# Expert blocks taken alternately from two halves of the block list, routing cut into pieces, and the first loads of an eight-core program reordered

### What is the reference?

```python
def _delta_rule(q, k, v, beta):              # H = 4 heads, Dk = Dv = 256
    def step(S, inp):
        q_t, k_t, v_t, b_t = inp
        pred = jnp.einsum('bhk,bhkv->bhv', k_t, S)
        err = (v_t - pred) * b_t[..., None]
        S = S + jnp.einsum('bhk,bhv->bhkv', k_t, err)
        o_t = jnp.einsum('bhk,bhkv->bhv', q_t, S)
        return (S, o_t)
# layer 0 attention
q = _l2norm(split(x @ Wq, Dk)); k = _l2norm(split(x @ Wk, Dk)); v = split(x @ Wv, Dv)
beta = jax.nn.sigmoid(x @ Wbeta)
o = _delta_rule(q, k, v, beta)
o = o * jax.lax.rsqrt(jnp.mean(o * o, axis=-1, keepdims=True) + RMS_EPS) * g_norm
x = _layernorm(x + o @ Wo)
# layer 0 ffn: 8 experts, top 2, and a shared expert of inner width 2048
scores = jax.nn.softmax(xt @ gate_w.T, axis=-1)
top_vals, idx = jax.lax.top_k(scores, 2)
xs = xt[:, None, :] * weights[:, :, None]
for e in range(8):
    mask = (idx == e)
    h = jax.nn.silu(jnp.einsum('tkd,hd->tkh', xs, w1[e]) + b1[e])
    x2 = jnp.einsum('tkh,dh->tkd', h, w2[e]) + b2[e]
    x3 = jnp.einsum('tkd,hd->tkh', xs, w3[e]) + b3[e]
    y = y + jnp.sum(x2 * x3 * mask[:, :, None], axis=1)
z = jax.nn.silu(xt @ sw1.T) * (xt @ sw2.T) @ sw3.T
x = _layernorm(x + y + z)
# layer 1: causal attention (16 heads of 64) and a gated ffn, each with a layernorm behind it
```

### Which lines change?

- Start: the constants and four input chunks (two of them in the buffers of `a.r`) are issued ahead of the four attention weights, which wait for them. Only six chunks are treated before the first iteration, not eight, and iteration i loads chunk i + 8, not i + 10.
- The zero rows are stored three blocks in an iteration from iteration 0 on, not all at once ahead of the input chunk of the first iteration.
- The first three of the six shared expert matrices are loaded in the last iterations of the attention, into the room of its weights that are no longer read; the other three follow behind the routing tables.
- The routing on VectorE is a generator: its first piece ends with the one-hot sums, the others run one after each of the shared expert's first steps. Token scatters start at step 8 and come every third step; the residual tiles are loaded ahead.
- Blocks are taken alternately from the first half (0 to 19, buffer 0) and from the second (20 to 38, buffer 1) of the sorted list. A gather moves nothing where the block before it in its half has the same expert. The bias gather stands ahead of that of w2.

```diff
+HALF = (NB + 1) // 2
...
+    a.xf += [r[:].rearrange("p (n t) -> p n t", n=ND) for r in a.r]
...
-    return i + 10 if i + 10 < NT else None
+    return i + 8 if i + 8 < NT else None
+
+
+def x_home(ch):
+
+    return ch if ch in (2, 3) else ch % 2
+
+
+def x_last(ch):
+
+    return ch - 4 if ch in (4, 5) else ch - 2
...
-        if ch >= 2:
-            c.sig("l0_x_cast").wait_ge(y, ch - 2)
-            c.sig("l0_beta_full").wait_ge(y, ch - 2)
-        c.sig(f"ld_xf{ch % 2}").then_inc(
-            y.dma_start(out=a.xf[ch % 2][:], in_=xin[:, :, ch * 128:(ch + 1) * 128]), ch, by=16)
+        if ch >= 4:
+            c.sig("l0_x_cast").wait_ge(y, x_last(ch))
+            c.sig("l0_beta_full").wait_ge(y, x_last(ch))
...
-    for ch in range(1, 8):
+    for ch in range(1, 6):
         load_x(ch)
-    for b in range(NB):
-        c.sig("z_rows").then_inc(y.dma_start(out=k.xs[b * 128:(b + 1) * 128, :], in_=c.inp["c_zero"]), "all", by=16)
...
+            for b in range(3 * i, min(3 * i + 3, NB)):
+                c.sig("z_rows").then_inc(y.dma_start(out=k.xs[b * 128:(b + 1) * 128, :], in_=c.inp["c_zero"]), "all", by=16)
...
-    for ch in range(8):
-        cast_x(ch)
+    cast_x(0)
+    cast_x(1)
+
+    c.sig("ld_const").wait_ge(g, "all")
+    c.sig("ld_xf2").wait_ge(g, 2)
+    c.sig("ld_xf3").wait_ge(g, 3)
+    for slot, nm in ((a.wq, "dwq"), (a.wk, "dwk"), (a.wv, "dwv"), (a.wo, "dwo")):
+        c.sig("ld_" + nm).then_inc(g.dma_start(out=slot[:], in_=c.inp[nm]), 0, by=16)
+    cast_x(2)
+    cast_x(3)
+    for ch in range(4):
         rootbeta(ch)
     for n in range(8):
         square_q(0, n)
+    for ch in range(4, 6):
+        cast_x(ch)
+        rootbeta(ch)
...
+    for ch in range(4, 6):
+        cast_x(ch)
+        rootbeta(ch)
     for i in iters():
         if i + 2 < NT:
             k_scale(i + 2)
@@ -478,24 +499,36 @@
             cast_w(2 * i)
             cast_w(2 * i + 1)
 
+        if i == 12:
+            c.sig("l0_q_full").wait_ge(g, 3, 7)
+            load_shared(c, k, g, "sw1T", 0)
+        if i == NT - 2:
+            c.sig("l0_k_full").wait_ge(g, NT - 1, 1)
+            load_shared(c, k, g, "sw2T", 0)
+            c.sig("l0_v_full").wait_ge(g, NT - 1, 1)
+            load_shared(c, k, g, "sw1T", 1)
...
     c.sig("ld_const").wait_ge(t, "all")
-    for ch in range(8):
+    for ch in range(4):
         beta(ch)
     c.sig("ld_dwq").wait_ge(t, 0)
     c.sig("l0_x_cast").wait_ge(t, 3)
-    c.sig("l0_b_sig").wait_ge(t, 7)
+    c.sig("l0_b_sig").wait_ge(t, 3)
     c.sig("l0_ones").wait_ge(t, 0)
     for n in range(8):
         if n >= 2:
             c.sig("l0_q_evac").wait_ge(t, 0, n - 2)
-        if n >= 3:
-            c.sig("l0_qn").wait_ge(t, 0, (n - 3) // 2)
+        if n >= 3 and n % 2 == 1:
+            q_norm2(0, n // 2 - 1)
+            c.sig("l0_qn").wait_ge(t, 0, n // 2 - 1)
         q_proj(0, n)
-        if n % 2 == 1:
-            q_norm2(0, n // 2)
+    q_norm2(0, 3)
+    for ch in range(4, 6):
+        beta(ch)
 
...
+def block(b):
+
+    return b // 2 if b % 2 == 0 else HALF + b // 2
+
+
 def scatter_tile(g, n):
 
-    return g * 4 + n // 4 if n % 4 == 2 else None
+    t, off = divmod(g * 16 + n - 8, 3)
+    return t if off == 0 and 0 <= t < NT else None
 
 
 def l0f_sp(c, k, y):
...
+    def load_xa(t):
+        if t >= 2:
+            c.sig("m_xs1").wait_ge(y, t - 2)
+            c.sig("m_xs2").wait_ge(y, t - 2)
+        c.sig(f"ld_xa{t % 2}").then_inc(y.dma_start(out=m.xa[t % 2][:], in_=k.x1[t * 128:(t + 1) * 128, :]), t, by=16)
+
+    def load_xz(t):
+        if t >= 2:
+            c.sig(f"st_z{t % 2}").wait_ge(y, t - 2)
+        c.sig(f"ld_xz{t % 2}").then_inc(y.dma_start(out=m.xz[t % 2][:], in_=k.x1[t * 128:(t + 1) * 128, :]), t, by=16)
+
+    for t in range(2):
+        load_xa(t)
+        load_xz(t)
+    for g, n in shared_order():
+        t = scatter_tile(g, n)
+        if t is not None and t + 2 < NT:
+            load_xa(t + 2)
+        if n == 15:
+            for t in range(4 * g, 4 * g + 4):
+                store_z(c, k, y, t)
+                if 1 <= t < NT - 1:
+                    load_xz(t + 1)
...
-    c.sig(f"ld_xg{b % 3}").then_inc(y.dma_start(out=k.m.xg[b % 3][:], in_=k.xs[b * 128:(b + 1) * 128, :]), b, by=16)
+    c.sig(f"ld_xg{b % 3}").then_inc(y.dma_start(out=k.m.xg[b % 3][:], in_=k.xs[block(b) * 128:(block(b) + 1) * 128, :]), b, by=16)
+
+
+def load_shared(c, k, g, nm, ih):
+    m = k.m
+    buf = {"sw1T": (m.w1[0], m.w3[0]), "sw2T": (m.w1[1], m.w3[1]), "sw3T": (m.w2[0], m.w2[1])}[nm][ih]
+    c.sig(f"ld_{nm}{ih}").then_inc(g.dma_start(out=buf[:], in_=c.inp[nm][ih * 128:(ih + 1) * 128, :]), 0, by=16)
 
 
 def l0f_pool(c, k, g):
     m = k.m
     m.lim_slot, m.lim_w, m.lim_b = g.to_reg(NB * 128 - 1), g.to_reg(NE * 128 - 1), g.to_reg(NE - 1)
-    for n, (buf, nm, ih) in enumerate(((m.w1[0], "sw1T", 0), (m.w1[1], "sw2T", 0), (m.w3[0], "sw1T", 1),
-                                       (m.w3[1], "sw2T", 1), (m.w2[0], "sw3T", 0), (m.w2[1], "sw3T", 1))):
-        c.sig(f"ld_{nm}{ih}").then_inc(g.dma_start(out=buf[:], in_=c.inp[nm][ih * 128:(ih + 1) * 128, :]), 0, by=16)
+    c.sig("ld_mix").wait_ge(g, "all")
+    for nm, ih in (("sw2T", 1), ("sw3T", 0), ("sw3T", 1)):
+        load_shared(c, k, g, nm, ih)
...
         gather_w(c, k, g, "w1", b + 2)
         gather_w(c, k, g, "w3", b + 2)
+        gather_bias(c, k, g, b + 2)
         gather_w(c, k, g, "w2", b + 2)
-        gather_bias(c, k, g, b + 2)
...
-    i = g.indirect_dma_start(buf[:], None, src, bass.IndirectOffsetOnAxis(ap=m.widx[:, b:b + 1], axis=0),
+    i = g.indirect_dma_start(buf[:], None, src, bass.IndirectOffsetOnAxis(ap=m.widx[:, block(b):block(b) + 1], axis=0),
...
+            if s == 1:
+                count_rows()
...
     c.sig("m_oh").then_inc(v.tensor_tensor(m.ohb[:], m.oh1[:], m.oh2[:], ALU.add), 0)
+    yield
     c.sig("m_cnt").wait_ge(v, 0)
...
+        if t % 8 == 7:
+            yield
...
-    done(v.tensor_tensor(m.same[:, 2:NB], m.eb[:, 2:NB], m.eb[:, 0:NB - 2], ALU.is_equal), "same")
-    done(v.memset(m.same[:, 0:2], 0.0), "same0")
+    done(v.tensor_tensor(m.same[:, 1:NB], m.eb[:, 1:NB], m.eb[:, 0:NB - 1], ALU.is_equal), "same")
+    for first in (0, HALF):
+        done(v.memset(m.same[:, first:first + 1], 0.0), ("first", first))
...
-    route_dve(c, k, v)
+    route = route_dve(c, k, v)
+    next(route)
     for g, n in shared_order():
         c.sig("m_up").wait_ge(v, g, n)
         c.sig("m_silu").wait_ge(v, g, n)
         if g > 0:
             c.sig("m_z").wait_ge(v, g * 4 - 1, 1)
         c.sig("m_zh").then_inc(v.tensor_tensor(m.zh[n][:], k.ps[2 + n % 2][:], m.g[n % 4][:], ALU.mult), g, n)
+        if g == 0 and n >= 1:
+            next(route, None)
```

More of the change, by code:

```diff
@@ L348, in load_x @@
     def load_x(ch):
-        if ch >= 2:
-            c.sig("l0_x_cast").wait_ge(y, ch - 2)
-            c.sig("l0_beta_full").wait_ge(y, ch - 2)
-        c.sig(f"ld_xf{ch % 2}").then_inc(
-            y.dma_start(out=a.xf[ch % 2][:], in_=xin[:, :, ch * 128:(ch + 1) * 128]), ch, by=16)
+        if ch >= 4:
+            c.sig("l0_x_cast").wait_ge(y, x_last(ch))
+            c.sig("l0_beta_full").wait_ge(y, x_last(ch))
+        c.sig(f"ld_xf{x_home(ch)}").then_inc(
+            y.dma_start(out=a.xf[x_home(ch)][:], in_=xin[:, :, ch * 128:(ch + 1) * 128]), ch, by=16)
     load_x(0)
@@ L377, in l0a_pool @@
     a = k.a
-    for slot, nm in ((a.wq, "dwq"), (a.wk, "dwk"), (a.wv, "dwv"), (a.wo, "dwo")):
-        c.sig("ld_" + nm).then_inc(g.dma_start(out=slot[:], in_=c.inp[nm]), 0, by=16)
     def cast_x(ch):
-        c.sig(f"ld_xf{ch % 2}").wait_ge(g, ch)
-        c.sig("l0_x_cast").then_inc(g.tensor_copy(k.xball[:, :, ch * 128:(ch + 1) * 128], a.xf[ch % 2][:]), ch)
+        c.sig(f"ld_xf{x_home(ch)}").wait_ge(g, ch)
+        c.sig("l0_x_cast").then_inc(g.tensor_copy(k.xball[:, :, ch * 128:(ch + 1) * 128], a.xf[x_home(ch)][:]), ch)
     def square_q(gr, n):
@@ L486, in beta @@
     def beta(ch):
-        c.sig(f"ld_xf{ch % 2}").wait_ge(t, ch)
+        c.sig(f"ld_xf{x_home(ch)}").wait_ge(t, ch)
         if ch > 0:
             c.sig("l0_b_sig").wait_ge(t, ch - 1)
-        if ch >= 8:
-            i = ch - 10
+        if ch == 4:
+            c.sig("l0_q_evac").wait_ge(t, 0, 7)
+            c.sig("l0_qn").wait_ge(t, 0, 3)
+        if ch >= 6:
+            i = ch - 8
             if 0 <= i - 1 < NT:
@@ L497, in beta @@
         for d in range(ND):
-            ins = t.matmul(G[1][:, 0:4], a.xf[ch % 2][:, d, :], a.bslot[:, d * 4:(d + 1) * 4], start=d == 0, stop=d == ND - 1)
+            ins = t.matmul(G[1][:, 0:4], a.xf[x_home(ch)][:, d, :], a.bslot[:, d * 4:(d + 1) * 4], start=d == 0, stop=d == ND - 1)
         c.sig("l0_beta_full").then_inc(ins, ch)
@@ L520, in transposes_x1 @@
             elif half == 1:
-                c.sig("l0_b_sig").wait_ge(t, 11)
+                c.sig("l0_b_sig").wait_ge(t, x_chunk(1))
             for n in range(4):
@@ L542, in kv_proj @@
```

(13 more changed lines are left out.)

### Where does the old version spend its time?

The page is one execution under the profiler, slowest core; times in us unless marked ns, Lnnn a source line. Parts: engine busy times, 40 slices in busy tenths (PEclk is TensorE's granted clock), DMA queues, the critical chain, the costliest instruction groups (busy, mean ns, idle before and its releaser), DMA issues.

```text
span 3169.7 us, 35780 instructions; the slowest of 8 cores (3085.3 to 3169.7 us)
## 1 busy us (share of the span) xinstructions
PE 2188.3 (69%) x11570; PEld 1089.7 (34%) x11570; DVE 1113.2 (35%) x1946; ACT 843.1 (27%) x1285; POOL 576.1 (18%) x777
## 2 busy tenths in 40 slices
PE   2575887777709999577677668043858769585787
PEld 2353555454504444233333334011313223122343
DVE  0043444444403222132233224134644544223666
ACT  0132333333201111021112112001224456393222
POOL 1221222211100100122222212122221121000122
PEclk9797888887759999798888889576978889798899
DMA  8827998895192222768776871722031120602111
GB/s 150 157 48 93 134 133 114 120 121 80 47 165 82 98 107 100 255 191 279 266 236 218 274 248 54 166 81 87 21 114 47 48 93 1 133 1 101 53 54 53
DMA packets 100884, 382.03 MB, mean 121 GB/s; under 512 B 32370, under 2 KB 49522, under 8 KB 88178
## 3 DMA queue, kind: packets, MB, share of 16 engines
q0 software_dynamic: 34000, 237.04, 34.7%
q1 hardware_dynamic: 66706, 142.72, 14.6%
HBM read 575.56 MB, written 131.33 MB: 223 GB/s over the span
## 4 chain that ended last, share of the span: by engine, by line
PE 48%; DMA 20%; DVE 11%; issue 7%; ACT 4%; another core or an unknown queue 4%; POOL 3%; SPq 1%; POOLq 1%; DVEq 0%; ACTq 0%
DMA m_bias<-b,m_bidx 8%; PE psm L1162 6%; PE psm L555 4%; DMA a_yb<-ys,slot 4%; PE psx L1162 4%; PE psm L1131 3%; PE psm L1123 3%; PE psx L1143 3%; PE psx L1636 3%; DMA d_xf<-xin 3%; PE psr L1598 3%; PE psm L679 2%; PE psm L1621 2%; DMA x<-a_ya 2%
## 5 line engine op out<-in xcount | busy, mean ns | idle before, releaser
L1674 ACT ACTIVATE a_p<-psm,a_negb 128x1024 bf16<-128x1024 f32 (+1 forms) x320 | 299.9, 986 | 286.4 <-PE psm L1621 284.0
L1162 PE MATMUL psm<-m_w,m_xT 128*128 128x512 bf16 x1248 | 277.9, 380 | 6.2 <-DMA m_w<-w3b,m_widx 4.8
L1636 PE MATMUL psx<-a_p,a_v 128*65 128x512 bf16 (+3 forms) x640 | 185.9, 374 | 97.5 <-DVE a_p L1759 52.6
L1162 PE MATMUL psx<-m_w,m_hT 128*128 128x512 bf16 x624 | 157.8, 411 | 36.5 <-ACT m_hT L1229 36.5
L1162 PEld LDWEIGHTS psm<-m_w,m_xT 128*128 128x128 bf16 x1248 | 121.9, 98 | 155.8 <-issue 10.7
L1225 ACT ACTIVATE m_h<-m_hb 128x512 bf16<-128x512 f32 x78 | 48.6, 630 | 441.9 <-DVE m_hb L1338 440.5
L1338 DVE TENSOR_TENSOR m_hb<-psm,m_bias 128x512 f32<-128x512 f32 x78 | 52.5, 689 | 237.3 <-DMA m_bias<-b,m_bidx 206.8
L1621 PE MATMUL psm<-a_qt,a_kt 64*128 64x512 bf16 (+3 forms) x640 | 120.3, 371 | 20.6 <-ACT a_p L1674 17.7
L782 ACT CAST d_PT<-psm 128x512 bf16<-128x512 f32 x96 | 57.0, 594 | 270.4 <-PE psm L589 270.4
L1131 PE MATMUL psm<-xb,m_w 128*128 128x512 bf16 x512 | 123.2, 384 | 4.8 <-DVE m_zh L1313 4.8
L1143 PE MATMUL psx<-m_w,m_zh 128*128 128x512 bf16 x512 | 113.2, 383 | 16.8 <-DVE m_xz L1327 12.5
(11 more groups left out here) (264 smaller groups left out, 3976.3 us busy)
## 6 DMA issues: line engine op xcount, KB each, us to landing
ys<-m_yt SPq DMA_DIRECT2D x39, 512.0 KB
w1b<-w1T POOLq DMA_DIRECT2D x8, 2048.0 KB, 29.8
w3b<-w3T POOLq DMA_DIRECT2D x8, 2048.0 KB, 30.4
w2b<-w2T POOLq DMA_DIRECT2D x8, 2048.0 KB, 30.1
xs<-c_zero SPq DMA_DIRECT2D x39, 256.0 KB, 23.0
m_xg<-xs SPq DMA_DIRECT2D x39, 256.0 KB
d_xf<-xin SPq DMA_DIRECT2D x16, 512.0 KB, 5.4
d_xtk<-xtok SPq DMA_DIRECT2D x16, 512.0 KB, 4.6
```

The lines of the kernel that those rows point to most:

```text
L1162: i = t.matmul(bank[half][:], xT[:, d, :], w[:, d * D + half * 512:d * D + half * 512 + 512], start=d == 0, stop=d == ND - 1)
L1636: i = t.matmul(k.psx[hi][0:65, c0:512], q.V65[kb][:, h * 65:h * 65 + 65], q.P[s % 4][:, hi, c0:512], start=kb == 0, stop=kb == 4 * qc + 3)
L1674: i = s.activation(q.P[n % 4][:, :, c0:512], k.sp[n % 2][:, :, c0:512], AF.Exp, bias=q.negb[qc % 2][:, hp:hp + 1], scale=0.125)
```

### How long did it take before?

| | |
|---|---|
| median of 3 runs | 3172.25 us (3156.31 to 3315.94) |
| profiled execution, its own time | 3171.41 us |
| its span on the slowest core (core 2) | 3169.7 us (the cores: 3085.3 to 3169.7) |
| TensorE matmul busy | 2188.3 us, 69% |
| VectorE, ScalarE, GpSimd busy | 1113.2, 843.1, 576.1 us |
| chain that ended last: PE, DMA, DVE | 48%, 20%, 11% |
| largest line of that chain | DMA m_bias<-b,m_bidx, 8% |
| mean granted TensorE clock | 0.842 |

### What did the forecast say?

The prediction took the kernel to wait on DMA in three places, layer 0 elsewhere bound by TensorE and short dependencies. Gains of 67 + 62 + 10 + 125 = 264 us gave 2908 us, range 2850 to 2985.

### Faster or slower?

New time over old: 0.937, so faster.

The changed kernel took 2971.35 us in the median against 3193.78 us for the kernel before on the same chips: a ratio of 0.937, with a 95% interval from 0.927 to 0.947. The ratio goes by the fast executions alone; both medians also hold executions in a slower state, in which the cores of one die, or of both, show a lower granted clock. The profiled execution took 2967.96 us by itself, and its slowest core (core 3) spanned 2966.4 us, 203 us less than the slowest core before.

A forecast was written before the change was run, and what follows sets the result against it.

The forecast's parts named there:

- the price of the zero rows in the attention: Layer 0 attention: zero rows, about 60 us of DMA work, share a stretch with DMA share 0.86; 15 us given back.
- the expert blocks: Expert stage: seven stops of 22.8 us, 160 us, fall to about 5 us each, 35 in all; gain 125 us.
- the gap between attention and shared expert: Ahead of the shared expert: TensorE's 72.4 us wait for the routing falls to about 10 us; gain 62 us.
- the projection: Start: query projection begins near 35 us in place of about 85, less two beta steps moved behind it; gain 40 us.
- the wait behind the zero stores: Start, at 111 us: TensorE's 42 us wait for a chunk behind the zero stores goes; gain 42 us.
- The shared expert: Shared expert stage: earlier scatters and residual loads may give another 10 us.
- The rival: Attention: input chunk late in eight first iterations, some 36 us each, 288 us; whole about 3255 us; chance of slower 0.01.
- Its other half: Expert blocks: changes in both halves coincide on the slowest core, which keeps another 60 us of the gain.

### Why was the prediction too fast, and what held?

The prediction forecast 264 us less than the 3172 of before, 2908 us, with a range from 2850 to 2985. The measured median of 2971.35 us lies near the upper end of that range: about 200 us came. Half of what is missing lies in one term, the price of the zero rows in the attention.

**The main cause of the gain** is the expert blocks: in the mean of the cores this stage went from 630.0 to 515.7 us, 114 us. With the blocks put back into the order of the list it took 623.2 us; with only the bias gather put back behind that of w2 it took 521.6. Taken from two halves, the blocks load 58 MB by GpSimd's queue in place of 113 MB. The forecast was 125 us: 160 us of waits before (seven changes of expert of 22.8 us each, read on the slowest core) less 35 that stay. Counted as the stage's time beyond 39 blocks of 12.48 us, the waits were 143 us in the mean of the cores before and 29 after (160 and 41 on the slowest core of each). So this step was right in its mechanism; it is 11 us too high in the mean mainly because the slowest core had stood for all. On core 3 the seven changes cost 40 us, 5.7 each where 5 were forecast: five changes by themselves cost 1.7 to 5.8 us, and the two that fell on neighbouring blocks 18.8 together; there GpSimd's queue moved 15.49 MB (1560 to 1625 us) and not the 7.87 of one change.

**The second gain** is the gap between attention and shared expert: from 101.2 to 34.7 us, 66.5 us, forecast 62. The wait for the routing fell from 72.4 to 6.2 us on the slowest cores. The routing pieces behind the first cost the shared expert nothing that the profile shows: TensorE's waits for m_zh, the tile that VectorE makes in each step, came to 9.2 us before and 4.7 after on the slowest cores. No run separates the cut of the routing from the earlier load of three of the shared expert's matrices.

**The step that failed** is the price of the zero rows in the attention. The prediction knew that their stores, about 60 us of DMA work by its estimate, would share the stretch from 200 to 700 us in which the DMA engines were already busy for 0.86 of the time, and gave back 15 us for it; iterations 0 to 15 took 55 us longer, 693.7 against 638.6. GpSimd's wait for input chunks from 155 to 900 us rose by just as much, from 52.5 to 107.3 us in the mean of the cores:

```profile
POOL xb L383 <- DMA d_xf<-xin: 60.5, 2, 35.9
```

```profile
POOL xb L392 <- DMA d_xf<-xin: 104.3, 3, 40.3
```

The first line is core 3 before, the second after (total, times, longest).

A rate was the wrong way to price it. The time isn't lost evenly, as it would be if the DMA engines were only fuller. On core 3 iterations 1, 3 and 4, in which a chunk is late, take 70.3, 67.3 and 66.1 us, 48 us more than the same three before (66.1, 45.1 and 44.7); the other nine of iterations 1 to 12 have zero stores too and take 41 to 49 us, 13 more in all, two of them with a late store of x1. In iteration 4 the DMA engines are busy for only 0.69 of the time. So a late chunk isn't late by its share of the bytes but by what is left of one or two casts: it lands 28 to 48 us after its issue. Charging the whole 60 us of DMA work would have come near the 55 lost, but by luck. The granted clock of the stretch from 200 to 700 us fell too, from 0.82 to 0.77, but it is low where TensorE waits (0.71 in iteration 4 and 0.88 in iteration 8, which has zero stores and no late chunk).

The packets show why a chunk is late. SyncE's issues at one such place, core 3 after the change (start us, us):

```profile
307.80 0.33 SPq L379 DMA_DIRECT2D d_xtk<-xtok  x1
308.18 3.42 SPq L381 DMA_DIRECT2D xs<-c_zero  x3
311.69 0.51 SPq L385 DMA_DIRECT2D x<-d_r  x1
312.36 0.39 SPq L365 DMA_DIRECT2D d_xf<-xin  x1
```

and two lines of GpSimd's, which issues two casts right behind:

```profile
313.85 0.62 POOL L450 DMA_DIRECT2D w1b<-w1T  x1
314.48 0.51 POOL L450 DMA_DIRECT2D w3b<-w3T  x1
```

Packets that start in each us from 308 on, by size, in the records of that core (4 KB: xtk and x1; 16 KB: zero rows; 512 B: the chunk, 1024 in all; 32 KB: a cast), the last column the mean of each us from 322 to 352:

```
us        308 309 310 311 312 313 314 315 316 317 318 319 320 321  322-352
4 KB        2  26  45  33  19   3   0   0  39  70  19   0   0   0   0
16 KB       0   0   0   1  11  12  12  11   1   0   0   0   0   0   0
512 B       0   0   0   0   0   0   0   0   0  42 215 202 116  71   3.7
32 KB       0   0   0   0   0   0   0   0   0   0   0   3   4   7   3.2
```

The packets come in the order of the issues: those of the zero rows start until 316 us, the chunk's only from 317 on, and those of the casts from 319 on, before the chunk is through. From there packets of the two kinds start in about equal numbers, 3.7 of 512 B to 3.2 of 32 KB in a us, though one takes 0.03 us and the other 4.5, as they would if the two queues took turns. Only as the casts end, from 355 to 358 us, do the last 249 come, and the chunk lands 46 us after its issue. Elsewhere, as at 200 us, the chunk was issued with a cast already under way, with the same end.

Before the change, on core 2 at the same place, the chunk's 1024 packets start from 321 to 324 us, and the first cast packet at 325.8: it was in time by under 2 us, with its last packet 5.6 us after its issue. The margin isn't a sharp edge: in the run with the 39 issues kept at 2 KB each, some chunks had up to 562 of their 1024 packets left when the first cast packet started, and were still through within 9 us of their issue.

That the bytes of the zero rows among the casts are the cause, and neither the earlier start nor SyncE's issue time, four runs support. With the zero stores moved behind the casts iterations 0 to 15 took 634.3 us; with that, and the 39 issues kept in their place with 2 KB each, 620.1 us; with the stores ahead of SyncE's wait but still among the casts 686.5 us; with all of them ahead of iteration 0, as before the change, 649.6 us. In the first three iteration 0 came as early as with the change, at 142, 138 and 142 us, so the earlier start alone doesn't make the waits.

**Smaller terms.** Iteration 0 came 63 us earlier, where 82 were forecast (40 for the projection, 42 for the wait behind the zero stores). The query projection began at 34.8 us, as forecast (35); but TensorE then waits 14.5 us on core 3 for a chunk that was issued at 17.5 us, among the loads of the four weights, which the sum left out. It is the same pattern: from 23 to 69 us about ten packets of 512 B start in each us beside about ten of 16 KB, and only as the weights end, from 70 to 74 us, do some 1500 come. The shared expert was to gain 10 us and lost 4: on core 3 a residual tile still comes late, the longest such piece of its chain being

```profile
1212.97 17.64 DMA m_xz<-x
```

The sum in the mean of the cores is 62.9 - 55.1 + 66.5 - 4.0 + 114.3 = 184.6 us where 264 were forecast. Of the 79 us that are missing 40 are the zero rows (55 lost for 15), 19 the start, 14 the shared expert and 11 the expert blocks; the gap ahead of the shared expert gave 4 more than forecast. Layer 1, whose code is unchanged, took 10.7 us less; why was not examined.

**The rival** that the prediction named, input chunks late in each of eight iterations, was the right mechanism, priced at 288 us where 55 came: one to two such waits on a core before, four to seven after, some of them for stores of x1. Its other half, that changes of expert coincide in both halves of the list on the slowest core, happened too, once, for 18.8 us in place of the 60 named.

What stays open is what the whole gains when the zero stores are moved behind the casts. Iterations 0 to 15 are then 59 us shorter, 22 us of that come back at the end of the attention, and the median, 2960.64 us, is 11 us lower with overlapping intervals; the slowest core of each run decides the metric, and which core meets one wait more varies. So these runs show the cost of the zero rows in the stage, not a better kernel beyond its uncertainty.

### What carries over to other kernels?

Here a small load that shared DMA engines with large casting transfers was either through within some 10 us or late by most of the transfer (28 to 48 us). Before putting anything more into the small load's queue, look at how many of its packets start ahead of the large transfer's first one, and not at the mean DMA share. When blocks sorted by key go round two weight buffers, take them from two halves of the list: each key is loaded about once, and the changes of the two buffers mostly fall apart in time; where two coincided here they cost 18.8 us together, and 1.7 to 5.8 where one stood by itself. Read a gain stage by stage on all cores, since here the same change won 63 us ahead of iteration 0 and lost 55 behind it, which a total hides.

### What did the runs show of the hardware?

A 512 KB input chunk landed in a median of 5.4 us before, and after the change in 28 to 48 us where it met casts; the casts beside it move in packet records of 32 KB, 4.5 to 4.7 us each in the median of a core, the chunk in records of 512 B of 0.03 us. A store of 256 KB of zero rows from HBM to HBM moved in 16 records of 16 KB, 1.1 us each in the median after and 1.4 to 1.5 before. At a change of expert the DMA engines moved 292 GB/s with one buffer's load, and 294 GB/s with both buffers' together: the rate stayed, the bytes halved.
